# Centering the features before a graph kernel's remaining panels, and a per-tile end for its last eight tiles

**Profiler page.** One profiled execution on the slowest core, in us unless ns is written; L12 is line 12 of the kernel. 1 busy time (PEld: TensorE's weight loads), 2 busy tenths in 40 slices (PEclk: granted clock), 3 DMA queues, 4 the chain that ended last, 5 costly groups with the idle time before them and its releaser, 6 DMA issues.

```text
span 389.7 us, 12437 instructions
## 1 busy us (share of the span) xinstructions
PE 373.7 (96%) x5826; PEld 221.8 (57%) x5826; DVE 289.6 (74%) x339; ACT 60.0 (15%) x157; POOL 39.6 (10%) x50
## 2 busy tenths in 40 slices
PE   4997999999999999999999999999999999999992
PEld 4663456645654664466456536644664574467982
DVE  6999359965982989398569829883985799298546
ACT  5511300400040013004000400220040004002221
POOL 4746600000000000000000000000000000000055
PEclk9999999999999999999999999999999999999999
DMA  8999999995993899299759939992996699200012
GB/s 273 390 386 382 387 385 385 384 386 200 388 386 143 295 387 384 68 394 386 255 193 387 385 119 333 386 359 84 391 387 226 224 387 385 89 2 2 5 57 81
DMA packets 55603, 108.39 MB, mean 278 GB/s; under 512 B 2528, under 2 KB 3552, under 8 KB 55552
## 3 DMA queue, kind: packets, MB, share of 16 engines
q1 hardware_dynamic: 54976, 107.49, 75.6%
q10 hardware_dynamic: 448, 0.05, 0.1%
q0 software_dynamic: 128, 0.07, 0.1%
HBM read 106.29 MB, written 1.31 MB: 276 GB/s over the span
## 4 chain that ended last, share of the span: by engine, by line
PE 88%; SPq 6%; DMA 3%; DVE 1%; ACT 1%; issue 0%
PE v_sum L571 41%; PE h_sum L600 32%; PE h_sum L627 8%; SPq L194 5%; DMA work<-adj_dram 3%; PE h_sum L614 2%; PE v_sum L614 2%; PE v_flip L579 1%; SPq L191 1%; PE h_sum L671 1%; PE v_sum L671 1%; PE v_sum L627 0%; PE h_sum L697 0%; DVE fin L510 0%; DVE h_acc L474 0%
## 5 line engine op out<-in xcount | busy, mean ns | idle before, releaser
L407 DVE STREAM_TRANSPOSE work<-work 128x1024 f32<-128x1024 f32 x200 | 227.6, 1207 | 0.0
L571 PE MATMUL v_sum<-work,e 128*64 128x256 f32 x1600 | 178.8, 381 | 1.6 <-DMA work<-adj_dram 1.6
L571 PEld LDWEIGHTS v_sum<-work,e 128*64 128x64 f32 x1600 | 112.6, 137 | 67.1 <-issue 10.0
L600 PE MATMUL h_sum<-work,v_rep 32*64 32x512 f32 x2304 | 125.9, 589 | 0.6 <-ACT v_rep L340 0.6
L600 PEld LDWEIGHTS h_sum<-work,v_rep 32*64 32x64 f32 x2304 | 51.3, 132 | 70.5 <-issue 69.8
L421 DVE TENSOR_TENSOR h_acc<-h_sum,h_acc 128x512 f32<-128x512 f32 (+1 forms) x64 | 31.2, 550 | 72.1 <-PE h_sum L600 59.5
L332 ACT COPY v_t<-v_sum 128x256 f32<-128x256 f32 x10 | 3.7, 372 | 261.6 <-PE v_sum L571 261.6
L280 POOL TENSOR_TENSOR work<-work,gamma 128x512 f32<-128x512 f32 x4 | 5.1, 1270 | 330.5 <-DVE work L489 330.5
L627 PE MATMUL h_sum<-work,v_rep 32*64 32x256 f32 x1184 | 37.2, 377 | 0.0
L627 PEld LDWEIGHTS h_sum<-work,v_rep 32*64 32x64 f32 x1184 | 27.9, 131 | 7.0 <-issue 3.5
L346 ACT COPY v_rep<-v_flip 32x256 f32<-32x256 f32 x80 | 29.0, 363 | 1.2
(11 more groups left out here) (95 smaller groups left out, 136.1 us busy)
## 6 DMA issues: line engine op xcount, KB each, us to landing
work<-adj_dram SPq DMA_DIRECT2D x90, 1024.0 KB, 14.1
work<-adj_dram SPq DMA_DIRECT2D x20, 512.0 KB, 12.0
xr<-x_dram SPq DMA_DIRECT2D x5, 256.0 KB, 4.4
out_dram<-xr SPq DMA_DIRECT2D x8, 128.0 KB, 1.8
out_dram<-xr SPq DMA_DIRECT2D x1, 256.0 KB, 2.1
gamma<-L_gnn_ln_gamma_dram POOLq DMA_DIRECT2D x1, 32.0 KB, 5.0
beta<-L_gnn_ln_beta_dram POOLq DMA_DIRECT2D x1, 32.0 KB, 5.7
w_two<-L_gnn_W_u_dram ACTq DMA_DIRECT2D x1, 16.0 KB, 3.2
```

The lines of the kernel that those rows point to most:

```text
L407: nc.vector.transpose(pair, pair).then_inc(pair_turned, 1)
L571: last = nc.tensor.matmul(v_sum[p % 2][D * h:D * h + D, 0:W // 2], e[:, t, :], work[:, p % 2, t, W // 2 * h:W // 2 * h + W // 2], start=t ...
L600: last = nc.tensor.matmul(h_sum[g][D * h:D * h + D, 0:WIDE * SQ].rearrange("d (b t r) -> d b t r", b=2, r=SQ), v_rep[SQ * g:SQ * g + SQ, s ...
```

**Old kernel.**

| what | before |
|---|---|
| median time | 390.94 us |
| the profiled execution, time / span | 391.52 us / 389.7 us |
| TensorE busy | 373.7 us, 96% |
| VectorE busy | 289.6 us, 74% |
| ScalarE / GpSimd busy | 60.0 / 39.6 us |
| DMA, mean over the span | 278 GB/s |
| granted TensorE clock | 0.998 |
| chain that ended last, TensorE's share | 88% |

**Reference program.**

```python
r = relu(layernorm(x))                    # over the 64 features
u = par_u[0] * par_u[1] * (diag_u[:, None] * r[:2048] @ W_u) + r[:2048]
i = par_i[0] * par_i[1] * (diag_i[:, None] * r[2048:] @ W_i) + r[2048:]
e = concatenate([u, i])
h = adj @ (adj.T @ e)
mu, var = mean(h, -1), var(h, -1)
out = (h - mu) * rsqrt(var + 1e-5) * ln_gamma + ln_beta + r + x
```

**Modification.**

`e` is centered over its 64 features in place, by a sum and one fused operation for each of five chunks of eight tiles on VectorE, after the first panel's sums have read it and the first panel's blocks are turned. The first panel's `v`, made of the uncentered `e`, is centered by multiplying with the centering matrix where it used to be transposed. The rows of `h` are then turned by transposes instead of products with the centering matrix. For the last eight tiles the plain products are made first, those with gamma after them in other banks; then each tile is scaled and added to its residual in one operation, and they are stored in two halves instead of one.

```diff
+            def center_e(c):
+                nc.vector.tensor_reduce(total[:, chunk(c)], e[:, chunk(c), :], AX_X, ALU.add).then_inc(e_summed, 1)
+                dve.wait_ge(e_summed, c + 1)
+                nc.vector.scalar_tensor_tensor(e[:, chunk(c), :], over_d(total[:, chunk(c)]), -1.0 / D, e[:, chunk(c), :],
+                                               ALU.mult, ALU.add).then_inc(e_centered, 1)
...
             turn(0, 4, PAIRS)
+            for c in range(CHUNKS):
+                center_e(c)
...
             def add_pairs(p, first, end):
+                if first == 0 and p == 1:
+                    pe.wait_ge(e_centered, CHUNKS)
                 if first == 0:
                     at_least(pe, v_taken, p - 1)
...
                 pe.wait_ge(v_taken, p + 1)
+                if p == 0:
+                    pe.wait_ge(pool_step, 4)
                 for k in range(JB // 2):
-                    last = nc.tensor.transpose(v_flip[:, P * k:P * k + P], v_t[:, P * k:P * k + P], ident[:])
+                    part = slice(P * k, P * k + P)
+                    if p == 0:
+                        last = nc.tensor.matmul(v_flip[:, part], v_t[:, part], center[:], start=True, stop=True)
+                    else:
+                        last = nc.tensor.transpose(v_flip[:, part], v_t[:, part], ident[:])
...
-            def center_group(m):
+            def flip_group(m):
                 for k in range(4):
-                    last = nc.tensor.matmul(fin_bank[m][:, P * k:P * k + P],
-                                            h_acc[:, 4 * m + k].rearrange("p g r -> p (g r)"), center[:],
-                                            start=True, stop=True)
-                last.then_inc(fin_centered, 1)
+                    last = nc.tensor.transpose(fin_bank[m][:, P * k:P * k + P],
+                                               h_acc[:, 4 * m + k].rearrange("p g r -> p (g r)"), ident[:])
+                last.then_inc(fin_flipped, 1)
...
+            def last_product(bank, half, a):
+                for k in range(NARROW // 2):
+                    last = nc.tensor.matmul(bank[:, D * k:D * k + D],
+                                            h_acc[:, WIDE + NARROW // 2 * half + k].rearrange("p g r -> p (g r)"),
+                                            fold[:, a, :], start=True, stop=True)
+                return last
+
             pe.wait_ge(gamma_ready, 1)
             for half in range(2):
                 pe.wait_ge(h_taken, G * (LAST_STEP + 2 + half + 1))
-                for k in range(NARROW // 2):
-                    last = nc.tensor.matmul(last_bank[half][:, P * k:P * k + P],
-                                            h_acc[:, WIDE + NARROW // 2 * half + k].rearrange("p g r -> p (g r)"),
-                                            center_fold[:].rearrange("p a d -> p (a d)"), start=True, stop=True)
-                last.then_inc(fin_centered, 1)
+                last_product(last_bank[half], half, 0).then_inc(fin_flipped, 1)
+            for half in range(2):
+                last_product(gamma_bank[half], half, 1).then_inc(gamma_done, 1)
...
-            def last_scale(half):
-                part = slice(NARROW // 2 * half, NARROW // 2 * half + NARROW // 2)
+            def last_rows(half):
                 dve.wait_ge(fin_rstd, TAIL + half + 1)
-                nc.vector.tensor_tensor(fin_z[:, TAIL, :].rearrange("p (b k d) -> p b k d", b=2, d=D)[:, half],
-                                        last_bank[half][:].rearrange("p (k a d) -> p k a d", a=2, d=D)[:, :, 1],
-                                        over_d(fin[:, 2, TAIL, part]), ALU.mult).then_inc(fin_scaled, 1)
+                dve.wait_ge(gamma_done, half + 1)
+                for k in range(NARROW // 2):
+                    t = NARROW // 2 * half + k
+                    row = xr[:, 2 * WIDE + t, :]
+                    nc.vector.scalar_tensor_tensor(row, gamma_bank[half][:, D * k:D * k + D], fin[:, 2, TAIL, t:t + 1], row,
+                                                   ALU.mult, ALU.add).then_inc(last_ready, 1)
 
             last_sum(0)
+            last_sum(1)
             last_inverse(0)
-            last_sum(1)
-            last_scale(0)
+            last_rows(0)
             last_inverse(1)
-            last_scale(1)
-            dve.wait_ge(fin_scaled, TAIL + 2)
-            nc.vector.tensor_tensor(xr[:, 2 * WIDE:T, :], xr[:, 2 * WIDE:T, :],
-                                    fin_z[:, TAIL, :].rearrange("p (a d) -> p a d", d=D),
-                                    ALU.add).then_inc(last_ready, 1)
+            last_rows(1)
...
-            sp.wait_ge(last_ready, 1)
-            sp.dma_start(tiles_of(out_users, out_items, 2 * WIDE, NARROW), xr[:, 2 * WIDE:T, :]).then_inc(stored, 16)
+            for half in range(2):
+                first = 2 * WIDE + NARROW // 2 * half
+                sp.wait_ge(last_ready, NARROW // 2 * half + NARROW // 2)
+                sp.dma_start(tiles_of(out_users, out_items, first, NARROW // 2),
+                             xr[:, first:first + NARROW // 2, :]).then_inc(stored, 16)
```

More of the change, by code:

```diff
@@ L65, in build @@
         center = sb("center", [P, P])
-        center_fold = sb("center_fold", [P, 2, D])
+        fold = sb("fold", [P, 2, D])
         w_two = sb("w_two", [P, 2, P])
@@ L97, in build @@
         last_bank = [late[2], late[3]]
+        gamma_bank = [early[0], early[1]]
         x_in = [sem(f"x_in{c}") for c in range(CHUNKS)]
@@ L134, in build @@
         e_ready = sem("e_ready")
+        e_summed = sem("e_summed")
+        e_centered = sem("e_centered")
         pair_added = sem("pair_added")
@@ L141, in build @@
         h_taken = sem("h_taken")
-        fin_centered = sem("fin_centered")
+        fin_flipped = sem("fin_flipped")
+        gamma_done = sem("gamma_done")
         fin_squared = sem("fin_squared")
@@ L216, in _ @@
                     sp.dma_start(tiles_of(out_users, out_items, first, 4), xr[:, first:first + 4, :]).then_inc(stored, 16)
-            sp.wait_ge(last_ready, 1)
-            sp.dma_start(tiles_of(out_users, out_items, 2 * WIDE, NARROW), xr[:, 2 * WIDE:T, :]).then_inc(stored, 16)
-            sp.wait_ge(stored, 16 * (2 * TAIL + 1))
+            for half in range(2):
[3 more added lines that the diff above has]
+                             xr[:, first:first + NARROW // 2, :]).then_inc(stored, 16)
+            sp.wait_ge(stored, 16 * (2 * TAIL + 2))
         @block.gpsimd
@@ L230, in _ @@
             nc.gpsimd.memset(ident[:], 0.0)
-            nc.gpsimd.memset(center_fold[:, 0, :], -1.0 / D)
+            nc.gpsimd.memset(fold[:, 0, :], 0.0)
             nc.gpsimd.memset(center[:], 0.0).then_inc(pool_step, 1)
@@ L235, in _ @@
                                     pattern=[[-1, P]], channel_multiplier=1).then_inc(ident_ready, 1)
-            nc.gpsimd.affine_select(out=center_fold[:, 0, :], in_=center_fold[:, 0, :], compare_op=ALU.not_equal,
-                                    fill=1.0 - 1.0 / D, base=0, pattern=[[-1, D]], channel_multiplier=1)
+            nc.gpsimd.affine_select(out=fold[:, 0, :], in_=fold[:, 0, :], compare_op=ALU.not_equal,
+                                    fill=1.0, base=0, pattern=[[-1, D]], channel_multiplier=1)
             nc.gpsimd.memset(center[0:D, 0:D], -1.0 / D).then_inc(pool_step, 1)
@@ L241, in _ @@
             pool.wait_ge(pool_step, 3)
-            nc.gpsimd.affine_select(out=center_fold[:, 0, :], in_=center_fold[:, 0, :], compare_op=ALU.not_equal,
-                                    fill=1.0 - 1.0 / D, base=-D, pattern=[[-1, D]], channel_multiplier=1)
+            nc.gpsimd.affine_select(out=fold[:, 0, :], in_=fold[:, 0, :], compare_op=ALU.not_equal,
+                                    fill=1.0, base=-D, pattern=[[-1, D]], channel_multiplier=1)
             nc.gpsimd.affine_select(out=center[:], in_=center[:], compare_op=ALU.not_equal, fill=1.0 - 1.0 / D, base=0,
@@ L273, in _ @@
             pool.wait_ge(pool_step, 4)
-            nc.gpsimd.tensor_tensor(center_fold[:, 1, :], center_fold[:, 0, :], gamma[:], ALU.mult).then_inc(gamma_ready, 1)
+            nc.gpsimd.tensor_tensor(fold[:, 1, :], fold[:, 0, :], gamma[:], ALU.mult).then_inc(gamma_ready, 1)
             for m in range(TAIL):
@@ L353, in fin_squares @@
             def fin_squares(m):
-                act.wait_ge(fin_centered, m + 1)
+                act.wait_ge(fin_flipped, m + 1)
                 nc.scalar.activation(fin_square[:, m, :], fin_bank[m][:], ACT.Square).then_inc(fin_squared, 1)
@@ L367, in _ @@
             for half in range(2):
[L368 to L371, removed]
+                act.wait_ge(fin_flipped, TAIL + half + 1)
+                nc.scalar.activation(fin_square[:, TAIL, D * NARROW // 2 * half:D * NARROW // 2 * half + D * NARROW // 2],
+                                     last_bank[half][:, 0:D * NARROW // 2], ACT.Square).then_inc(fin_squared, 1)
                 act.wait_ge(fin_var, TAIL + half + 1)
@@ L682, in _ @@
```

(10 more changed lines are left out.)

**After the run.** The edit cost 3.3% of the run time.

The changed kernel takes 404.28 us (median of 4 runs, 403.85 to 404.66) against 391.14 us before: 1.0334 times the time, with an interval of 1.0316 to 1.0352. It is 13.14 us slower; the forecast was 402.2 us, between 400.0 and 403.6.

The account below looks back on a forecast made before the run. The prediction took TensorE, busy 96% of the span, to bound the kernel. Its terms were 390.9 + 11.1 (wait) + 1.7 (slow restart) - 1.5 (end) = 402.2 us, between 400.0 and 403.6.

Parts of the forecast that it names:

- The wait holds the wide step for about 11 us: Behind panel 0, TensorE waits for all five centered chunks, ending at 49.3 to 50 us; wide step about 11 us late.
- the sum: Whole kernel: 390.9 + 11.1 + 1.7 - 1.5 = 402.2 us; with a quick restart 400.5.
- The slow restart: At the wide step, TensorE may restart slowly after long idling, as at the kernel's start; 1 to 2 us lost.
- The end saves 1.5 us: Kernel's end: transposes replacing two sets of centering products save 1.9 us; an extra store issue costs 0.45; about 1.5 stays.
- the seam: Place behind panel 0 where VectorE idles 10.19 us and centering would fit, but TensorE's new wait precedes the wide step.
- The way to the other side: Wide step not held, centering hidden in VectorE's idle time, only the end counts: about 389.4 us; faster given 0.03.

**Why the prediction missed its range, though its mechanism held.**

The main cause of the outcome is where TensorE waits for the centered e: in a call for panel 1 with an empty range, ahead of panel 0's wide step, which doesn't read e. It made the step start 11.39 us late and take 2.58 us longer at half clock. With that wait moved behind the wide step, and nothing else, the kernel took 391.09 us instead of 404.28, no different from before (391.19 on the same chip).

- **The wait holds the wide step for about 11 us.** Right. The step began at 50.00 instead of 38.61 us, 11.39 late against 11.1 in the sum, and TensorE's idle time ended on VectorE's last fused operation (11.87 us). A chunk alone had a period of 1.33 us, close to the 1.32 that was assumed; the first two chunks, beside GpSimd's additions, took 1.74 and 1.67 us. The fused operation reads two tensors from SBUF and took 1.14 and 1.04 us there against 0.69 alone; one addition of GpSimd took 1.59 instead of 1.27. The Trainium skill, "GPSIMD Engine Reference", Specifications, says that the two engines share their SBUF interfaces and contend when VectorE reads two SBUF inputs; the trace agrees in these numbers.
- **The slow restart costs 1 to 2 us, 1.7 in the sum.** This is the step that failed, by its size. The cause was right: the granted clock was 0.50 when the wide step began, until about 55 us, and the step took 16.57 instead of 13.99 us, a loss of 2.58. With TensorE kept busy by 26 unneeded products through the same wait, the step started at 49.76 us, took 13.99 us at a clock of 1.00, and the kernel took 401.44 us, 2.84 less. The size had been taken from a slow stretch of 4.2 us at the kernel's first products, as half of it, but half of 4.2 is 2.1, and the lower 1.7 stood without a reason. The wide step ran slow for longer, over 5 us, and lost half of each of these microseconds. Why the first stretch was shorter is not shown: the profile gives it a granted clock of 1.00, though eight rows of the same kind of product took 1.95 us in it and 1.16 behind it. With e centered twice, which makes the wait 17.98 us, the loss was 2.88 us. The Trainium skill, "TensorE: Matmul & The Clock Gate", HAM oscillation, describes the same pattern for waits on loads: such a wait between bursts of products leaves the next burst at 1.2 GHz. The windows of this trace agree for a wait on VectorE, 0.50 from 42 to 55 us.
- **The end saves 1.5 us.** Right in size, in the changed kernel's own trace with some luck. Two sets of eight turns took 1.09 us each instead of 2.05, and the two traces differ by 1.66 us from the start of panel 1's products on. Of these the last rows were ready only 0.92 us earlier (333.40 instead of 334.32 us behind panel 1's first product), as the last products ran at half clock; the other 0.74 us came behind them, where the second half's store was expected to cost 0.45: 2.11 instead of 2.85 us to the end of the span. With the wait moved the last rows were ready at 332.73 us, 1.59 earlier, and 3.01 us followed. The end alone, with everything at the seam left out, took 0.9962 times the time before (0.994 to 0.9983), about 1.5 us less.
- **The way to the other side, 389.4 us if the wide step were not held.** Too low: with the wait moved it was 391.09 us. The centering hidden in VectorE's idle time, together with v's product and with the old end, cost 0.6 us (1.0016 times before), where nothing had been put; the rest of the difference stays open.
- **The sum.** 390.9 + 11.4 + 2.6 - 1.7 is 403.2 by the traces, 1.0 above the forecast and still within its range; 0.9 of it is the restart. The median of 404.28 is another 1.1 above: before's median rose by 0.2 us as a run was added, its profiled execution was 0.38 us above that median, and the one of after 0.43 below its own. A range whose top lay at 403.6, 1.4 above the forecast, had no room for a restart that long together with this spread.

**What to carry to other kernels.**

Put a wait at the first instruction that reads what is waited for, not in a helper that may be called with nothing to do: here the engine that bounds the kernel stood still for 11.4 us ahead of work that didn't need the data, while an idle slot of 10 us for the centering lay right beside it. Price such a stall as the idle time plus half of the time that the work behind it runs at half clock, and take that second term from the dense work that follows: it was paid once, 2.58 us behind a stall of 12 us and 2.88 behind one of 18. Where a stall can't be avoided, unneeded products can hold the clock if they end about when the wait does: 26 of them gave back 2.84 us, while 48 ended 9 us behind the wait and the kernel took 410.18 us.

**What the runs showed of the hardware that was not expected.**

- A product of 128 x 128 weights with 256 f32 columns took 0.44 us (52 rows for 26 products in 11.39 us), while the kernel's products with 64 weight columns, sent in turn to two halves of the array, took 0.24 us each (16 rows for 8 products in 1.95 us).
- Halving the columns of the last plain products from 128 to 64 hardly shortened them: eight rows took 1.08 us, before 1.13; each weight load still took 192 ns.
- At the changed kernel's end the granted clock fell to 0.50 too, and the gamma products of the last eight tiles took 3.00 us; with the wait moved they took 1.95 at full clock. With only the end of the change, and no stall ahead of the wide step, they took 3.33 us, with the clock at 0.50 from 382 us on, so it falls without the stall too. In the changed kernel these products are in the chain that ended last, as VectorE's last four rows waited for them:

```profile
399.03 0.86 DVE L541 SCALAR_TENSOR_TENSOR xr<-v_sum,fin,xr 128x64 f32<-128x64 f32 x4 [0.75 <-PE v_sum L716]
```

Counted from panel 1's first product, these rows were ready 0.67 us later than with the wait moved, but the span ended 2.11 instead of 3.01 us behind them, so from that product to the end the two kernels took about as long, 335.5 and 335.7 us. What the slow products cost in other executions is not shown.
